# Half of the expert sums of token tiles three to five as three fp32r products, and four remainder subtractions moved to GpSimd

## The chip, the cores and the metric

The kernel runs on one core of a Trainium2 chip. The metric is device time of one execution in microseconds. Three executions of the kernel before took 260.84, 261.81 and 261.72 us, median 261.72 us. The profile is of one further execution of 259.86 us, whose first and last instructions lie 258.1 us apart (the span). The engines are named as in the profile: PE (TensorE; PEld is its weight load), DVE (VectorE), ACT (ScalarE), POOL (GpSimd), SP (the DMA queue's own).

## The reference

One layer of a vision transformer on 16 images of 37 tokens (592 tokens, 256 features), all in float32:

```python
h = tokens(x)                                   # patches @ W + b, class token, positions
h = h + attention(layernorm(h)) @ w_o           # 16 heads, rotary, causal inside an image
hn = layernorm(h)
q = (hn @ w_queries.T).reshape(b, t, 2, 4, 32)  # two halves, four heads
sx, ix = top_k(q[half 0] . keys, 8)
sy, iy = top_k(q[half 1] . keys, 8)
scores, pos = top_k(sx[:, None] + sy[None, :], 8)    # 8 experts per head and token
indices = (ix * 128 + iy)[pos]                  # gather clips them to 4096 experts
ew = silu(hn . down_embed[indices]) * softmax(scores)
experts = sum(ew * up_embed[indices])
mlp = (silu(hn @ w_gate.T) * (hn @ w_up.T)) @ w_down.T
out = h + mlp + experts
```

## The kernel before

Nothing is gathered. The 4096 experts are 32 groups of 128 (`EX = 32`); the kernel computes silu(hn . down_embed) for all of them and all tokens, and then multiplies it by a weight that is zero for the experts that a token did not choose. It goes through these stages, each engine with its own instruction list in the order of the code, and semaphores between the lists:

1. Embedding, attention and the two layernorms (0 to about 81 us). Tokens stand in six groups of up to 111 rows. For the last groups, `hidden(gi)` on DVE (L645) adds the attention output to h, `rstd` on POOL (L346, L348) and `hidden_norm(gi)` on DVE (L542) normalise it, PE transposes it (`hidden_T`, L882), and ACT copies it out twice, as float32 and as fp32r (`hn_copy`, L454). PE's `project(gi)` (L1008) waits for ACT's copy of the attention output (L476) and for the `hidden` of the group before. In the same stretch ACT rounds the gate and up matrices to fp32r (`gated_copy`, L417) and DVE subtracts to get what the rounding left out (`gated_rest`, L660). The queries (L1041) follow.
2. Dense experts (about 89.5 to 162 us). A float32 product is built here from three fp32r products: high part by high part, high by low, low by high (L1107; the embedding at L892 does the same). POOL makes the high and low parts of the expert matrix two groups at a time (`de_hi` L379, `de_lo` L381). Beside it DVE does the top-k selection. The gate and up products (L1080) come after the fourth expert group and need all four results of `gated_rest` (semaphore `gated_lo`).
3. Routed experts (from 164 us). Tokens stand in five tiles j = 0 to 4, four of 128 tokens and one of 80, and each tile in rounds of up to 32 tokens, 19 rounds in all (0 to 3 are tile 0, 16 to 18 the last tile). For round n, `build_slots(n)` on DVE writes one-hot matrices with the softmax weights (L707, L710, L714) into one of `RING = 5` slots; `one_hot(n)` on PE (L1164, 32 products) turns them into weights per expert in PSUM; DVE multiplies them onto the silu values in place (L862, the "round product"), which signals `g_ready`. When all rounds of a tile are done, `experts(j, lo, hi, n_g)` on PE (L1145) sums over the expert groups lo to hi, with the 128 or 80 tokens as stationary operand and the 256 columns of `ue` as moving operand, in plain float32. `opened(j)` (L1133) opens the sum with the mlp's product, and `finish(j)` on DVE (L850) adds the residual. PE does the rounds of tile j between the quarters of the expert sum of tile j - 1.

The order on PE and DVE is written out by hand. DVE builds slots ahead of the rounds: before the routed stage rounds 0 to 4, after round 3 the rounds 5, 6 and 7, and from round 4 on one build after each round product, four rounds ahead. `weights(IC, TILES, 2)` (L799 to L818), which the last tile's slots need, stands after round 9.

Of the kernel before, what the change touches and what calls it, by code (L numbers as in the profile page):

```python
# [38 lines left out]
Q = 4  # L39
# [14 lines left out]
SPLITS = 4  # L54
FIRST = TT // ROUND
EPS = 1e-5
WSCALE = float(2 ** 14)
# [31 lines left out]
def vit_tower(nc, patches, w_tok, pos_rows, add_rows, w_qkv, w_o, wq_t, keys_pairs, down_t, up_e,  # L89
              gate_t, up_t, wdown_t, consts, out):  # L90
    ctx = ExitStack()
    with ctx:
# [31 lines left out]
        resid = rows[:, :].rearrange("p (j d) -> p j d", j=TILES)  # L124
        actT = sb("actT", [128, IC, T])
        de = sb("de", [128, 2, DC, 256])
        de_hi = sb("de_hi", [128, SPLITS, DC, 256], F32R)
# [39 lines left out]
        vT = slots[:, DC * T:3 * DC * T].rearrange("p (k b two s) -> p k b two s", k=DC, b=B, two=2)  # L167


        ue_flat = ue[:, :, :].rearrange("p e n -> p (e n)")  # L170
# [100 lines left out]
        pe_s, sil_ready = sem("pe_s"), sem("sil_ready")  # L271
        lg_ready, lg_exp, slots_ready = sem("lg_ready"), sem("lg_exp"), sem("slots_ready")
        pe_p, g_ready, pe_out, fin_ready = sem("pe_p"), sem("g_ready"), sem("pe_out"), sem("fin_ready")

# [62 lines left out]
        def _(pool):  # L337
# [22 lines left out]
            def probabilities(gi):  # L360
# [5 lines left out]
                                        ALU.mult).then_inc(prob_ready, 1)  # L366

            for i in range(EX // 2):
                if i == 2:

                    probabilities(0)
                    for gi in range(NG):
                        if gi + 1 < NG:
                            probabilities(gi + 1)
                        rstd(NG + gi, gi)
                pool.wait_ge(ld_de[i % 2], 16 * (i // 2 + 1))
                if i >= SPLITS:
                    pool.wait_ge(pe_s, 2 * (i - SPLITS + 1))
                nc.gpsimd.tensor_copy(de_hi[:, i % SPLITS], de[:, i % 2]).then_inc(split_ready, 1)  # L379
                pool.wait_ge(split_ready, 2 * i + 1)  # L380
                nc.gpsimd.tensor_tensor(de_lo[:, i % SPLITS], de[:, i % 2], de_hi[:, i % SPLITS].bitcast(F32),  # L381
                                        ALU.subtract).then_inc(split_ready, 1)

        @block.scalar
        def _(act):
# [114 lines left out]
            for j, seg in enumerate(SEGS):  # L500
# [8 lines left out]
                if j < IC:  # L509
                    act.wait_ge(pe_gate, j + 1)  # L510
                    if j >= 2:
                        act.wait_ge(gu_done, j - 1)
                    nc.scalar.activation(halves(sg[j % 2]), ps[:, 2:4, 0:HALF], ACT.Silu).then_inc(gate_act, 1)
            act.wait_ge(lg_ready, 2)
            nc.scalar.activation(ex[:, IC:TILES], ex[:, IC:TILES], ACT.Exp).then_inc(lg_exp, 1)

        @block.vector
        def _(dve):
# [8 lines left out]
            def behind():  # L527

                dve.wait_ge(*newest[0])
# [124 lines left out]

            def gated_rest(u):

                dve.wait_ge(act_gated, u + 1)
                raw, hi, lo = ((gate_raw, gate_hi, gate_lo), (up_raw, up_hi, up_lo))[u // 2]
                behind()
                chain(nc.vector.tensor_tensor(lo[:, u % 2, :], raw[:, u % 2, :], hi[:, u % 2, :].bitcast(F32),  # L660
                                              ALU.subtract), gated_lo)

            values(0)
# [6 lines left out]
            for gi in range(1, NG):  # L670
                softmax_back(gi)
                if gi + 1 < NG:
                    softmax_front(gi + 1)
                if gi >= 2:
                    hidden_norm(gi - 2)
                if gi + 1 == NG:
                    gated_rest(0)
                    gated_rest(1)
                hidden(gi - 1)
            hidden_norm(NG - 2)  # L680
            hidden(NG - 1)
# [160 lines left out]
            def finish(j):  # L842
# [4 lines left out]
                if j >= 2:  # L847
# [4 lines left out]
                      fin_ready)  # L852

            for i, (j, t0, w) in enumerate(rounds):
                dve.wait_ge(pe_p, i + 1)
# [15 lines left out]
                if t0 + w == valid(j) and j >= 1:  # L871
                    finish(j - 1)
# [3 lines left out]
        def _(pe):  # L876
# [259 lines left out]
            def experts(j, lo, hi, n_g):  # L1136

                v = valid(j)
                acc = ps[0:Q * v, 4 + j % 2, 0:D]
                if lo == 0:  # L1140
# [118 lines left out]
```

## Time and profile before

| | |
|---|---|
| three executions | 260.84, 261.81, 261.72 us; median 261.72 us |
| profiled execution | 259.86 us, span 258.1 us |
| PE busy | 231.5 us (90%) |
| DVE busy | 173.3 us (67%) |
| ACT busy | 64.2 us (25%) |
| POOL busy | 55.0 us (21%) |
| L1145, expert sums on PE | 320 instructions, 73.2 us |
| L862, round products on DVE | 19 instructions, 22.7 us |

A busy PE is not PE at its peak, because matmuls overlap: the spacing of a run of matmuls says more than the length that one is given. A plain float32 matmul stands as two instructions in the trace, an fp32r one as one. The chain of waits is followed back from the last instruction, at each step to what released it, so its rows are the work on which the end depends.

### The profile page before, as it was taken

Reading aid. Unit: us, or ns where it says so; the run is one execution under the profiler, and the core shown is the slowest. Engines: PE = TensorE matmul, PEld = TensorE weight load, DVE = VectorE, ACT = ScalarE, POOL = GpSimd, SP = SyncE. Lnnn points to the kernel's source line nnn. Section 1 sums busy time; section 2 is a strip of 40 time slices with the busy share of each in tenths; the row PEclk is TensorE's granted clock in tenths of the full one; section 3 lists DMA queues with packets and bytes.
Section 4 is the critical chain, followed back from the end, with each engine's and each line's share of the span. In section 5 each row is a group of like instructions: output and inputs, shape, how many; then the busy total and the mean of one; then the engine's idle time right before and its main releaser. Section 6 shows DMA issues by size and latency. Waiting matters only on the chain.

```text
span 258.1 us, 5540 instructions
## 1 busy us (share of the span) xinstructions
PE 231.5 (90%) x2308; PEld 195.8 (76%) x2308; DVE 173.3 (67%) x455; ACT 64.2 (25%) x118; POOL 55.0 (21%) x71
## 2 busy tenths in 40 slices
PE   0897974789976899999999999979999999999996
PEld 0896653768752499999998999868888888888763
DVE  0938199767786339999999999899978574321000
ACT  3801118324463242424235543300000000000000
POOL 5014137023442522415142530000000000000000
PEclk9999999999996899999999999999999999999999
DMA  7980000050101272161134420300000000000000
GB/s 239 388 259 0 0 1 0 6 162 20 32 27 52 83 226 73 39 197 52 44 93 155 142 100 3 98 0 3 0 23 3 20 3 0 23 0 3 20 0 13
DMA packets 14808, 16.77 MB, mean 65 GB/s; under 512 B 848, under 2 KB 13248, under 8 KB 14784
## 3 DMA queue, kind: packets, MB, share of 16 engines
q1 hardware_dynamic: 13776, 15.44, 18.8%
q10 hardware_dynamic: 1008, 0.99, 1.2%
q8 instruction: 18, 0.29, 0.5%
q14 instruction: 6, 0.05, 0.1%
HBM read 15.22 MB, written 1.21 MB: 64 GB/s over the span
## 4 chain that ended last, share of the span: by engine, by line
PE 49%; DVE 42%; issue 3%; ACT 2%; ACTq 1%; POOL 1%; DVEq 0%
PE ps L1145 28%; DVE topi L729 5%; DVE top L726 4%; PE ps L892 3%; PE ps L967 3%; PE ps L1164 3%; PE ps L1041 2%; DVE big L582 2%; DVE pick L766 2%; PE ps L1133 2%; DVE big L862 2%; DVE xn L542 2%; DVE topf L735 2%; PE ps L917 2%; DVE besti L746 2%
## 5 line engine op out<-in xcount | busy, mean ns | idle before, releaser
L1145 PE MATMUL ps<-ue,big 128*128 128x256 f32 (+1 forms) x320 | 73.2, 384 | 1.4 <-DVE big L862 1.4
L1145 PEld LDWEIGHTS ps<-ue,big 128*128 128x128 f32 (+1 forms) x320 | 57.0, 182 | 12.6 <-issue 1.8
L1107 PE MATMUL ps<-hn_hi,de_hi 128*128 128x296 f32 x128 | 38.8, 303 | 0.5 <-DVE actT L781 0.5
L1107 PE MATMUL ps<-hn_lo,de_hi 128*128 128x296 f32 x128 | 38.4, 300 | 0.0
L1107 PE MATMUL ps<-hn_hi,de_lo 128*128 128x296 f32 x128 | 38.3, 299 | 0.0
L862 DVE TENSOR_TENSOR big<-ps,big 128x1024 f32<-128x1024 f32 (+1 forms) x19 | 22.7, 1197 | 19.3 <-PE ps L1164 17.9
L507 ACT ACTIVATE big<-ps 128x592 f32<-128x592 f32 x32 | 21.1, 666 | 39.7 <-PE ps L1107 39.7
L1107 PEld LDWEIGHTS ps<-hn_hi,de_hi 128*128 128x128 f32 x128 | 24.0, 188 | 2.4 <-issue 1.3
L1107 PEld LDWEIGHTS ps<-hn_hi,de_lo 128*128 128x128 f32 x128 | 24.2, 189 | 0.0
L1107 PEld LDWEIGHTS ps<-hn_lo,de_hi 128*128 128x128 f32 x128 | 24.0, 188 | 0.0
L381 POOL TENSOR_TENSOR de_lo<-de,de_hi 128x512 fp32r<-128x512 f32 x16 | 21.4, 1337 | 1.3
L379 POOL CAST de_hi<-de 128x512 fp32r<-128x512 f32 x16 | 10.6, 663 | 40.2 <-PE ps L1107 37.2
L850 DVE SCALAR_TENSOR_TENSOR xn<-ps,rows 128x256 f32<-128x256 f32 (+1 forms) x5 | 2.1, 423 | 22.5 <-PE ps L1145 22.5
L892 PE MATMUL ps<-gate_hi,patch_hi 128*111 128x256 f32 (+1 forms) x24 | 7.5, 312 | 7.6 <-DVE patch_lo L550 7.6
L1164 PEld LDWEIGHTS ps<-late,slots 64*128 64x128 f16 x592 | 9.8, 94 | 5.2 <-issue 4.5
L714 DVE TENSOR_TENSOR late<-eqx,wsel 128x1024 f16<-128x1024 f16 (+1 forms) x19 | 13.2, 693 | 0.7
L726 DVE MAX8 top<-ps 128x8 f32<-128x128 f32 x40 | 8.9, 286 | 6.0 <-PE ps L1067 5.1
L710 DVE TENSOR_TENSOR slots<-iota_rep,packT 128x1024 f16<-128x1024 f16 (+1 forms) x19 | 12.7, 671 | 0.0
L1164 PE MATMUL ps<-late,slots 64*128 64x64 f16 x592 | 11.7, 190 | 0.0
L729 DVE FIND_INDEX8 topi<-top,ps 128x8 uint32<-128x128 f32 x40 | 10.9, 290 | 0.0
L892 PE MATMUL ps<-wtok_lo,patch_hi 128*111 128x256 f32 (+1 forms) x36 | 10.6, 295 | 0.0
L1008 PE MATMUL ps<-big 128*111 128x256 f32 (+1 forms) x24 | 7.5, 439 | 3.2 <-ACT big L476 2.2
(131 smaller groups left out, 374.8 us busy)
## 6 DMA issues: line engine op xcount, KB each, us to landing
de<-in_down_t SPq DMA_DIRECT2D x16, 256.0 KB, 2.8
ue<-in_up_e SPq DMA_DIRECT2D x4, 1024.0 KB, 6.3
big<-in_patches SPq DMA_DIRECT2D x6, 296.0 KB, 5.3
big<-in_w_tok ACTq DMA_DIRECT2D x6, 128.0 KB, 5.8
big<-in_w_qkv SPq DMA_DIRECT2D x1, 768.0 KB, 8.5
h_scratch<-big SPq DMA_DIRECT2D x5, 111.0 KB
downT<-in_wdown_t SPq DMA_DIRECT2D x1, 512.0 KB, 8.6
slots<-in_gate_t SPq DMA_DIRECT2D x1, 512.0 KB, 4.2
```

What stands on the lines that cost most here:

```text
L379: nc.gpsimd.tensor_copy(de_hi[:, i % SPLITS], de[:, i % 2]).then_inc(split_ready, 1)
L381: nc.gpsimd.tensor_tensor(de_lo[:, i % SPLITS], de[:, i % 2], de_hi[:, i % SPLITS].bitcast(F32), ALU.subtract).then_inc(split_ready, 1)
L507: nc.scalar.activation(halves(sil[:, e, :]), ps[:, dense_bank(e):dense_bank(e) + 2, 0:HALF], ACT.Silu).then_inc(sil_ready, 1)
L710: chain(nc.vector.tensor_tensor(R[:, s_i, 0:c], iota_rep[:, :, :].unsqueeze(1).broadcast_to([128, c, 128, 2]), by_pairs(packT[:, j, 1, t0: ...
L714: chain(nc.vector.tensor_tensor(A[:, s_i, 0:c], eqx[:, 0:c].unsqueeze(2).broadcast_to([128, c, 2 * QL, EX, 2]), wsel[:, j, t0 // 2:t0 // 2 ...
L726: chain(nc.vector.max(top[:, p, hh, :], simv[:, hh // 2, hh % 2]))
L729: chain(nc.vector.max_index(topi[:, p, hh, :], top[:, p, hh, :], simv[:, hh // 2, hh % 2]), sim_read if hh == FH - 1 else dve_chain)
L862: chain(nc.vector.tensor_tensor(dst, pv, dst, ALU.mult), g_ready)
L892: last = mm(ps[0:r, gi, 0:D], cells[:, k, own], w, start=(k == 0 and m == 0), stop=(k == KC_TOK - 1 and m == 2))
L1107: last = mm(ps[:, dense_bank(e) + a, 0:HALF], half[:, (e // 2) % SPLITS, k, own], src[:, k, a * HALF:(a + 1) * HALF], start=(n == 0), stop ...
L1145: last = mm(acc, sil[:, e, j * 128:j * 128 + Q * v], ue[:, e, :], start=False, stop=(e == EX - 1))
L1164: last = mm(ps[:, bank + i, QL * EX * t:QL * EX * (t + 1)], R[own, n % RING, t // 2, :, t % 2], A[own, n % RING, t // 2, QL * a:QL * (a + ...
```

## The change

Expert groups 0 to 15 (`SPLIT_E = EX // 2`) of tiles 2, 3 and 4 (`SPLIT_FROM = 2`) are summed by three fp32r products each instead of one float32 product. The other 16 groups of these tiles and all of tiles 0 and 1 stay. This needs high and low parts of both operands:

- of `ue`, groups 0 to 15: ACT writes `ue_hi` in eight parts of 128x512 after the dense stage. `ue_lo` is `ue - ue_hi`: parts 0 to 2 by POOL once the first round product is done, parts 3 to 7 by DVE, one in each of the rounds 5 to 9 (`up_rest`).
- of the weighted silu values: for each of the eleven rounds 8 to 18 ACT copies 16 groups, 128x16x4x8, to `w_hi`, and DVE subtracts in place (`weighted_rest`). `w_hi` lies in the columns of tiles 0 and 1 of the silu buffer, so ACT waits until those are summed.

`ue_hi` and `ue_lo` lie where the dense stage's matrices were. DVE builds one round less ahead (rounds 5 and 6 after round 3, then i + 3), and `weights(IC, TILES, 2)` moves from round 9 to round 12. Apart from that, `gated_rest` goes from DVE to POOL, all four after the last `hidden_norm` and ahead of the third `de_hi`.

```diff
 # POOL
+                    pool.wait_ge(hn_ready, NG)
+                    for u in range(2 * DC):
+                        gated_rest(u)
...
+            pool.wait_ge(g_ready, 1)
+            for c in range(POOL_PARTS):
+                pool.wait_ge(ue_top, c + 1)
+                nc.gpsimd.tensor_tensor(up_part(ue_lo, c), up_part(ue, c), up_part(ue_hi, c).bitcast(F32),
+                                        ALU.subtract).then_inc(ue_pool, 1)
 # ACT
+            act.wait_ge(pe_s, EX)
+            act.wait_ge(ld_ue, 16 * 4)
+            for c in range(SPLIT_E // 2):
+                nc.scalar.copy(up_part(ue_hi, c), up_part(ue, c)).then_inc(ue_top, 1)
             act.wait_ge(lg_ready, 2)
...
+            for i in range(SPLIT_FROM * FIRST, len(rounds)):
+                j = rounds[i][0]
+                act.wait_ge(pe_out, j - 1)
+                act.wait_ge(g_ready, i + 1)
+                nc.scalar.copy(of_round(w_hi(j), i), weighted(sil, i)).then_inc(w_top, 1)
 # DVE
-                if gi + 1 == NG:
-                    gated_rest(0)
-                    gated_rest(1)
...
-            gated_rest(2)
             hidden_norm(NG - 1)
-            gated_rest(3)
...
                 chain(nc.vector.tensor_tensor(dst, pv, dst, ALU.mult), g_ready)
+                last = t0 + w == valid(j)
+                if j >= SPLIT_FROM and last:
+                    weighted_rest(i)
                 if i == FIRST - 1:
-                    for ahead in range(RING, FIRST + RING - 1):
-                        build_slots(ahead)
-                elif FIRST <= i < len(rounds) - RING + 1:
-                    build_slots(i + RING - 1)
-                if i == 9:
+                    build_slots(RING)
+                    build_slots(RING + 1)
+                elif FIRST <= i < len(rounds) - 3:
+                    build_slots(i + 3)
+                if j >= SPLIT_FROM and not last:
+                    weighted_rest(i)
+                if FIRST < i <= FIRST + SPLIT_E // 2 - POOL_PARTS:
+                    up_rest(i - FIRST - 1 + POOL_PARTS)
+                if i == 12:
                     weights(IC, TILES, 2)
 # PE, experts(j, lo, hi, n_g)
                     pe.wait_ge(g_ready, n_g)
+                    if j >= SPLIT_FROM:
+                        pe.wait_ge(w_rest, n_g - SPLIT_FROM * FIRST)
+                if j == SPLIT_FROM and lo < SPLIT_E:
+                    pe.wait_ge(ue_pool, POOL_PARTS)
+                    pe.wait_ge(ue_dve, -(-hi // 2) - POOL_PARTS)
                 for e in range(lo, hi):
-                    last = mm(acc, sil[:, e, j * 128:j * 128 + Q * v], ue[:, e, :], start=False, stop=(e == EX - 1))
+                    if j < SPLIT_FROM or e >= SPLIT_E:
+                        last = mm(acc, sil[:, e, own], ue[:, e, :], start=False, stop=(e == EX - 1))
+                        continue
+                    mm(acc, w_hi(j)[:, e, :], ue_hi[:, e, :], start=False, stop=False)
+                    mm(acc, w_hi(j)[:, e, :], ue_lo[:, e, :], start=False, stop=False)
+                    mm(acc, sil_r[:, e, own], ue_hi[:, e, :], start=False, stop=False)
```

In the changed kernel the lines have other numbers. On DVE at the end of attention, L660 is `gated_rest`, L645 is `hidden` (L701 in the changed kernel), and L688 the first `hn_lo`. Before:

```order
L660 TENSOR_TENSOR gate_lo<-slots,gate_hi 128x512 x2
L645 TENSOR_TENSOR big<-ps,big 111x256
L534 BN_STATS stats<-big 111x6
L536 BN_AGGR mv<-stats 111x2
L542 TENSOR_SCALAR xn<-big,mv,rs 111x256
L645 TENSOR_TENSOR big<-ps,big 37x256
L534 BN_STATS stats<-big 37x6
L536 BN_AGGR mv<-stats 37x2
L660 TENSOR_TENSOR up_lo<-slots,up_hi 128x512
L542 TENSOR_SCALAR xn<-big,mv,rs 37x256
L660 TENSOR_TENSOR up_lo<-slots,up_hi 128x512
L688 TENSOR_TENSOR hn_lo<-rows,hn_hi 128x2x555
```

And in the changed kernel, the same place on DVE:

```order
L701 TENSOR_TENSOR big<-ps,big 111x256
L590 BN_STATS stats<-big 111x6
L592 BN_AGGR mv<-stats 111x2
L598 TENSOR_SCALAR xn<-big,mv,rs 111x256
L701 TENSOR_TENSOR big<-ps,big 37x256
L590 BN_STATS stats<-big 37x6
L592 BN_AGGR mv<-stats 37x2
L598 TENSOR_SCALAR xn<-big,mv,rs 37x256
L731 TENSOR_TENSOR hn_lo<-rows,hn_hi 128x2x555
```

The four subtractions are gone from this list, two of them from ahead of `hidden`.

On DVE in round 8 up to the product of round 9, before (L862 is the round product, the three rows behind it are one `build_slots`):

```order
L862 TENSOR_TENSOR big<-ps,big 128x4x32x8
L707 TENSOR_TENSOR eqx<-iota_rep,packT 128x256
L710 TENSOR_TENSOR slots<-iota_rep,packT 128x1024
L714 TENSOR_TENSOR late<-eqx,wsel 128x1024
L862 TENSOR_TENSOR big<-ps,big 128x4x32x8
```

And in the changed kernel, where L917 is the round product, L900 `weighted_rest` and L906 `up_rest`:

```order
L917 TENSOR_TENSOR big<-ps,big 128x4x32x8
L750 TENSOR_TENSOR eqx<-iota_rep,packT 128x256
L753 TENSOR_TENSOR slots<-iota_rep,packT 128x1024
L757 TENSOR_TENSOR late<-eqx,wsel 128x1024
L900 TENSOR_TENSOR sil_r<-big,sil_r 128x16x4x8
L906 TENSOR_TENSOR ue_lo<-ue,ue_hi 128x512
L917 TENSOR_TENSOR big<-ps,big 128x4x32x8
```

Two subtractions of 512 elements now stand between one round product and the next. In rounds 11 and 15, the last of their tiles, `weighted_rest` stands directly behind the round product, ahead of the build.

## Rows read from the trace of the kernel before

**Rows 1.** Page, part 2: busy tenths in 40 slices of 6.45 us.

```profile
PE   0897974789976899999999999979999999999996
```

**Rows 2.** Chain of waits, expert stage: start us, length us, what, count.

```profile
169.80 3.69 PE ps L1145 x16
178.22 0.59 PE ps L1164 x32
205.97 3.65 PE ps L1145 x16
224.66 4.51 PE ps L1145 x20
241.72 13.83 PE ps L1145 x64
```

**Rows 3.** Chain of waits around the end of attention.

```profile
76.88 0.70 DVE gate_lo L660
...
78.48 0.44 DVE big L645
...
81.20 0.62 PE ps L882 x2
82.48 5.24 PE ps L1041 x8
```

**Rows 4.** PE by stretch: us, busy (count), granted clock, DMA, GB/s.

```profile
81.00:85.00 4.00, 3.12 (x5) 0.50 0.47 141
```

**Rows 5.** Timeline of DVE, expert stage: start us, length us, what.

```profile
174.93 1.23 DVE L862 TENSOR_TENSOR big<-ps,big 128x1024 f32<-128x1024 f32 x1
176.26 0.29 DVE L707 TENSOR_TENSOR eqx<-iota_rep,packT 128x256 f16<-128x256 f16 x1
...
177.99 1.23 DVE L862 TENSOR_TENSOR big<-ps,big 128x1024 f32<-128x1024 f32 x1
...
186.96 0.42 DVE L850 SCALAR_TENSOR_TENSOR xn<-ps,rows 128x256 f32<-128x256 f32 x1
...
194.63 0.19 DVE L799 TENSOR_REDUCE den<-ex 128x4 f32<-128x32 f32 x1
...
196.54 1.23 DVE L862 TENSOR_TENSOR big<-ps,big 128x1024 f32<-128x1024 f32 x1
```

**Rows 6.** Chain of waits: embedding products (window 11:25), first dense products.

```profile
10.92 5.67 PE ps L892 x48
...
89.75 3.33 PE ps L1107 x24
```

**Rows 7.** Groups by line and form: what, count | busy us, mean ns.

```profile
L660 DVE TENSOR_TENSOR gate_lo<-slots,gate_hi 128x512 fp32r<-128x512 f32 x2 | 1.4, 692 | 0.2
...
L381 POOL TENSOR_TENSOR de_lo<-de,de_hi 128x512 fp32r<-128x512 f32 x16 | 21.4, 1337 | 1.3
...
L417 ACT CAST gate_hi<-slots 128x512 fp32r<-128x512 f32 x2 | 1.2, 620 | 0.0
```

**Rows 8.** Timeline of the same stretch, other engines.

```profile
78.08 0.22 ACT L476 COPY big<-ps 128x74 f32<-128x74 f32 x1
...
79.05 1.89 PE L1008 MATMUL ps<-big 128*37 128x256 f32 x4 [1.04 <-DVE big L645]
...
88.61 0.48 DVE L688 TENSOR_TENSOR hn_lo<-rows,hn_hi 128x74 fp32r<-128x74 f32 x1 [2.62 <-ACT hn_hi L454]
```

**Rows 9.** Timeline, POOL and DVE side by side.

```profile
32.14 3.20 DVE L582 TENSOR_TENSOR big<-ps,con 128x592 f32<-128x592 f32 x4 [4.80 <-PE ps L917]
...
36.23 2.77 POOL L357 TENSOR_TENSOR big<-slots,con 128x592 f32<-128x592 f32 x2 [9.39 <-DVE slots L589]
...
36.94 3.21 DVE L582 TENSOR_TENSOR big<-ps,con 128x592 f32<-128x592 f32 x4
...
98.44 1.29 POOL L381 TENSOR_TENSOR de_lo<-de,de_hi 128x512 fp32r<-128x512 f32 x1
...
98.51 1.30 DVE L735 CAST topf<-topi 128x128 f16<-128x128 uint32 x1
```

More of the change, by code:

```diff
@@ L55 @@
 FIRST = TT // ROUND
+SPLIT_E = EX // 2
+SPLIT_FROM = 2
+POOL_PARTS = 3
 EPS = 1e-5
@@ L125, in vit_tower @@
         actT = sb("actT", [128, IC, T])
+        dense_base = nc.sbuf_base
         de = sb("de", [128, 2, DC, 256])
@@ L167, in vit_tower, with w_hi, of_round, weighted @@
         vT = slots[:, DC * T:3 * DC * T].rearrange("p (k b two s) -> p k b two s", k=DC, b=B, two=2)
+        ue_hi = nc.alloc_sbuf_tensor_at("ue_hi", [128, SPLIT_E, D], F32R, offset=dense_base)
+        ue_lo = nc.alloc_sbuf_tensor_at("ue_lo", [128, SPLIT_E, D], F32R, offset=dense_base + 4 * SPLIT_E * D)
+        sil_r = nc.alloc_sbuf_tensor_at("sil_r", [128, EX, T], F32R, offset=big_base)
+        def w_hi(j):
+            at_j = (j - SPLIT_FROM) % 2 * 128
+            return sil_r[:, 0:SPLIT_E, at_j:at_j + Q * valid(j)]
+        def of_round(tile, i):
+            t0, w = rounds[i][1:]
+            return tile.rearrange("p e (q t) -> p e q t", q=Q)[:, :, :, t0:t0 + w]
+        def weighted(tile, i):
+            j = rounds[i][0]
+            return of_round(tile[:, 0:SPLIT_E, j * 128:j * 128 + Q * valid(j)], i)
+        def up_part(tile, c):
+            return tile[:, 2 * c:2 * c + 2, :]
         ue_flat = ue[:, :, :].rearrange("p e n -> p (e n)")
@@ L272, in vit_tower @@
         lg_ready, lg_exp, slots_ready = sem("lg_ready"), sem("lg_exp"), sem("slots_ready")
+        ue_top, ue_pool, ue_dve, w_top, w_rest = (
+            sem("ue_top"), sem("ue_pool"), sem("ue_dve"), sem("w_top"), sem("w_rest"))
         pe_p, g_ready, pe_out, fin_ready = sem("pe_p"), sem("g_ready"), sem("pe_out"), sem("fin_ready")
@@ L366, in probabilities, with gated_rest @@
                                         ALU.mult).then_inc(prob_ready, 1)
+            def gated_rest(u):
+                pool.wait_ge(act_gated, u + 1)
+                raw, hi, lo = ((gate_raw, gate_hi, gate_lo), (up_raw, up_hi, up_lo))[u // 2]
+                if u == 2:
+                    pool.wait_ge(gated_lo, 2)
+                nc.gpsimd.tensor_tensor(lo[:, u % 2, :], raw[:, u % 2, :], hi[:, u % 2, :].bitcast(F32),
+                                        ALU.subtract).then_inc(gated_lo, 1)
             for i in range(EX // 2):
@@ L513, in _ @@
                     nc.scalar.activation(halves(sg[j % 2]), ps[:, 2:4, 0:HALF], ACT.Silu).then_inc(gate_act, 1)
+            act.wait_ge(pe_s, EX)
+            act.wait_ge(ld_ue, 16 * 4)
+            for c in range(SPLIT_E // 2):
+                nc.scalar.copy(up_part(ue_hi, c), up_part(ue, c)).then_inc(ue_top, 1)
             act.wait_ge(lg_ready, 2)
             nc.scalar.activation(ex[:, IC:TILES], ex[:, IC:TILES], ACT.Exp).then_inc(lg_exp, 1)
+            for i in range(SPLIT_FROM * FIRST, len(rounds)):
+                j = rounds[i][0]
+                act.wait_ge(pe_out, j - 1)
+                act.wait_ge(g_ready, i + 1)
+                nc.scalar.copy(of_round(w_hi(j), i), weighted(sil, i)).then_inc(w_top, 1)
         @block.vector
@@ L653, in hidden_norm @@
                 scaled(NG + gi, r, h[0:r, gi, :], xn[0:r, gi % 2, :], hn_ready)
[L655 to L661, printed above, removed]
             values(0)
@@ L852, in finish, with weighted_rest, up_rest @@
                       fin_ready)
+            def weighted_rest(i):
+                dve.wait_ge(w_top, i - SPLIT_FROM * FIRST + 1)
+                chain(nc.vector.tensor_tensor(weighted(sil_r, i), weighted(sil, i),
+                                              of_round(w_hi(rounds[i][0]).bitcast(F32), i), ALU.subtract), w_rest)
+            def up_rest(c):
+                dve.wait_ge(ue_top, c + 1)
+                chain(nc.vector.tensor_tensor(up_part(ue_lo, c), up_part(ue, c), up_part(ue_hi, c).bitcast(F32),
+                                              ALU.subtract), ue_dve)
             for i, (j, t0, w) in enumerate(rounds):
@@ L862, in _ @@
                 chain(nc.vector.tensor_tensor(dst, pv, dst, ALU.mult), g_ready)
+                last = t0 + w == valid(j)
+                if j >= SPLIT_FROM and last:
+                    weighted_rest(i)
                 if i == FIRST - 1:
-                    for ahead in range(RING, FIRST + RING - 1):
-                        build_slots(ahead)
-                elif FIRST <= i < len(rounds) - RING + 1:
-                    build_slots(i + RING - 1)
-                if i == 9:
+                    build_slots(RING)
[7 more added lines that the diff above has]
+                if i == 12:
                     weights(IC, TILES, 2)
-                if t0 + w == valid(j) and j >= 1:
+                if last and j >= 1:
                     finish(j - 1)
@@ L1139, in experts @@
                 acc = ps[0:Q * v, 4 + j % 2, 0:D]
+                own = slice(j * 128, j * 128 + Q * v)
                 if lo == 0:
```

## The prediction

> **What bounds the kernel now.** I read the page first: over 40 slices PE is at nine tenths or more from the fifteenth to the last but one, with one exception, so the last 160 us are mostly PE's own [rows 1]. Then the chain of waits. From 169.80 us to the end it is PE alone: the expert sums, each quarter of eight groups in 3.65 us, a round's one-hot products in 0.59 us, and the last tile in 13.83 us [rows 2]. Whatever PE does faster there shortens the kernel, as long as nothing that PE waits for becomes late. Earlier, at the end of attention, the chain goes through DVE and through the two subtractions of `gated_rest` at 76.88 us, then PE's transpose at 81.20 and the queries [rows 3]; PE has half its clock from 81 to 85 us, the 1.2 GHz level [rows 4]. Last the timeline of DVE in the routed stage: a round product comes 1.33 us ahead of the next instruction (174.93 to 176.26), a build takes 1.73 us (176.26 to 177.99) [rows 5]. A round of PE is 3.65 + 0.59 = 4.24 us [rows 2], so DVE uses 3.06 us of each and has some 1.2 us to spare. The change spends that.
>
> **PE in the routed stage.** Before, 16 instructions take 3.65 us, 0.228 us each, so a group of two costs 0.456 us; in the last tile 13.83 us / 32 = 0.432 us [rows 2]. What an fp32r product of 256 columns costs is in the embedding: 48 in 5.67 us, 0.118 us each, with at most 111 tokens as stationary operand. The dense products have the full 128 stationary columns, but 296 moving ones: 24 in 3.33 us, 0.139 us, which by columns (256/296) is 0.120 us [rows 6]. The two agree, so I take 0.120, with 0.118 and 0.139 as ends. Three products are then 0.360 us. Tiles 2 and 3 gain 16 x 0.096 = 1.54 us each, tile 4 gains 16 x 0.072 = 1.15 us, together 4.23 us (4.5 at 0.118, 1.5 at 0.139). The Trainium skill ("TensorE: Matmul & The Clock Gate", LDWEIGHTS) gives a weight load as columns divided by 1.2, which is 107 ns for 128 columns and would hide behind 256 moving columns; by it the sum would be the one at 0.118. No row here has 128 stationary beside 256 moving columns in fp32r.
>
> **DVE in the routed stage.** Each added subtraction has 512 elements a partition. The same operation with contiguous operands is 0.692 us, two of them take 1.60 us from 76.88 to 78.48 [rows 3, 7], so 0.80 us with the handover. `weighted_rest` reads and writes runs of eight; the round product does that too and takes 1.23 us for 1024 elements [rows 5], one element per cycle like the contiguous one, so I take 0.80 us for it as well. The upper end is 1.31 us, as for a DVE operation that meets a held port (below). Nothing before shows less than 0.69.
>
> Now step through DVE from round 4 on. The one-hot products of round 4 end at 169.80 + 3.69 + 0.59 = 174.08 us [rows 2]; DVE now has two builds instead of three ahead of this and is there in time. Until the last remainder of tile 2 (round 11): 8 products x 1.33 + 7 builds x 1.73 + 5 `up_rest` and 4 `weighted_rest` x 0.80 + one `finish` (0.42 us plus handover, 0.5) + one wait for ACT's copy, where product and remainder stand back to back (0.62 us [rows 7] plus two handovers of 0.1, 0.82) = 31.3 us, so 205.4 us. PE comes for it at 205.97 us [rows 2]: 0.6 us in hand. Until the last remainder of tile 3 (round 15): 12 products 15.96, 11 builds 19.03, 13 remainders 10.4, two `finish` 1.0, two waits for ACT 1.64, and `weights`, 194.63 to 196.54 us [rows 5], 1.91; sum 49.9 us, so 224.0 us, and 224.1 at PE. PE itself came at 224.66 us [rows 2] and would now come 1.54 us earlier, at 223.12. So PE waits 1.0 us there, the first wait of this stage: tile 2 gives back 1.0 of its 1.54 us. DVE is saturated from 174 to 224 us, and every 0.1 us on the 13 remainders costs 1.3 us. Behind that it has room: the last remainder (round 18) is due near 235 us, PE wants it near 239. The stage gains 4.23 - 1.0 = 3.2 us.
>
> **ACT and POOL in the routed stage.** ACT is idle there but for one small exponential: eight copies of 0.62 us [rows 7] run from about 163 to 168 us, ahead of anything that needs them. POOL's three subtractions of 1.34 us [rows 7] run beside the first round products, from about 166 to 170 us. Those products are on the path to PE's first expert sum, but read PSUM and SBUF, and such operations were not slowed by POOL: four of them took 3.20 us alone and 3.21 us beside POOL's multiplies [rows 9]. I count nothing; were POOL late, DVE's next build would lose up to 1.3 us and has 0.9 us of room (three builds fitted until 174.93, two are there now).
>
> **The end of attention.** Without the two subtractions `hidden` can start at 76.88 instead of 78.48 us [rows 3]. But `project` at 79.05 us waits for that and for ACT's copy, which ends at 78.30 us [rows 8]. So it starts at about 78.35, 0.7 us earlier; the transpose at 81.20 [rows 3] came 0.26 us after `project`'s end (79.05 + 1.89 = 80.94) because DVE's xn was late, and that is now early, so 0.7 to 0.95. I take 0.8 us for everything that follows. The third subtraction stood in a wait for POOL, the fourth ahead of an `hn_lo` that had time. The other ends: nothing, or 0.8 + 1.6 us if PE keeps its full clock (second rival).
>
> POOL now does four subtractions of 1.34 us [rows 7] from about 82.3 us (an estimate: the last group's small steps of DVE and POOL take some 2 us behind `project`, which now ends at 80.2) to 87.7, then the third and fourth split of expert matrices, until about 91.6. PE wants the four results and the third split after four expert groups, each half of a 24-product row, 3.33 / 2 = 1.67 us, from 89.75 us [rows 6]: at about 95.6 even if it starts 0.8 earlier. That cover is 4 us deep. The risk is the port. DVE and POOL do hold each other up: a cast of 128 elements on DVE, begun 0.07 us after a subtraction of POOL, lasted 1.30 us, until POOL was done (99.81 and 99.73 us) [rows 9]. The second `hn_lo` (0.48 us at 88.61 [rows 8]) releases the dense stage, ends at 89.09, 0.6 us ahead of the first product's row [rows 6], and now comes about when POOL is at its fourth subtraction: held for a whole one it costs up to 0.7 us, which would eat the gain of this stretch. The Trainium skill ("SBUF — State Buffer", Who interferes with whom) says that a DVE operation with two SBUF inputs contends with a POOL operation that reads SBUF, and that whoever starts first blocks the other; by it `hn_lo` can be held, and the sum would be 3.3 instead of 4.0 us. I take it as in time, since POOL's fourth should be at its end by 87.8.
>
> **Sum.** 3.2 + 0.8 = 4.0 us. From the profiled execution of 259.86 us (span 258.1) that is 255.9; it was 1.86 us below the median of the runs, from which it is 257.7 us. I forecast 257.3 us for a median.
>
> **Rivals.**
> 1. A small gain: the full 128 stationary columns hold a product at 0.139 us, and `hn_lo` is held by POOL. PE then gains 1.5 us and does not wait at tile 3; the front gains nothing: 261.7 - 1.5 = 260.2 us. For it: no row has this shape. Against it: the scaled dense row agrees with the embedding's [rows 6].
> 2. A larger gain: PE keeps its clock at the end of attention because it waits less. Eight query products at full speed would be 8 x 2 x 0.228 = 3.65 us (twice the columns of an expert instruction) instead of 5.24 us [rows 2, 3], 1.6 us less: 257.3 - 1.6 = 255.7 us, with `project` faster too 255. Against it: most of the idle time ahead of 78 us is unchanged.
> 3. DVE becomes the bound (slower). If each of the 13 remainders costs 1.4 us with its handover, DVE is ready for tile 3 8 us later, at 232 us; PE waits 9 us and gains 4.2, and with 0.8 from the front the kernel is slower by some 4 us: 265.5 us. It turns from faster to slower where a remainder costs 0.31 us more than I took, 1.1 us. If only the eight strided ones reach 1.33 us, it is about even, 261.8 us. For it: the saturated DVE, and these operations are all new in shape. Against it: the round product's one element per cycle in the same runs of eight [rows 5], and POOL has nothing to do after 170 us.
> 4. fp32r here not faster at all, as if each product ran at the float32 pace. Against it: the embedding's rows are one record a product [rows 6]. Far slower if it were so.
>
> **Chances and range.** My forecast 0.63, the small gain 0.13, the larger gain 0.10, DVE the bound 0.07 for slower and 0.06 for even, fp32r not faster 0.01. What a measurement can tell from no change is about 0.5%, 1.3 us; half of the small gain counts as no change. So faster 0.63 + 0.10 + 0.07 = 0.80, within 0.13, slower 0.07 (the last rival rounded in). The range goes from the larger gain, 254.5, to the small one, 260.4 us.
>
> **What would show it.** The expert rows of tiles 2 to 4 split into L1216 to L1218 with three instructions every 0.36 us; the last tile takes about 12.7 instead of 13.83 us. Between rounds 5 and 15 DVE has no idle time, and PE's one new wait, about 1 us, is for L900 ahead of tile 3. L900 and L906 take 0.69 us. `project` comes 0.7 us earlier, the dense stage 0.8. I am wrong if L900 takes over 1 us, if PE waits at tile 2 as well, if the products stand 0.139 us apart, or if the first dense product does not move.

## The result and the profile after

Four executions of the changed kernel took 256.32, 252.40, 257.63 and 252.43 us, median 254.38; before, four took 260.84 to 261.91, median 261.76 us. The median is 7.4 us lower, where 4 were forecast, and lies just below the range of 254.5 to 260.4. A fifth, which that median leaves out, took 251.99 us, and four more executions of the same kernel 251.65, 251.88, 251.48 and 257.51 us. These nine fall into two groups by the clock that PE was granted over the execution: six at 251.5 to 252.4 us with a mean of 1.0, three at 256.3 to 257.6 us with 0.98 to 0.987, as all those of the kernel before have. The median of four lies between the groups, where no execution does. The first group against the kernel before gives 0.9645 [0.9614, 0.9675], in the repetition 0.9659 [0.9604, 0.9715]. I have a profile of each group: A of 251.65 us (span 249.5), B of 256.32 us (span 254.2).

PE by stretch (us, busy and count, granted clock, DMA share, GB/s), profile A:

```profile
78.00:82.00 4.00, 2.81 (x9) 1.00 0.25 69
82.00:86.00 4.00, 3.32 (x15) 1.00 0.30 100
```

and profile B:

```profile
78.00:82.00 4.00, 2.63 (x25) 0.80 0.11 33
82.00:86.00 4.00, 4.00 (x6) 0.50 0.45 136
```

B has the stretch at half clock (0.50, the level of 1.2 GHz) that the kernel before has [rows 4]; A has none and stays at 2.4 GHz. What hangs on it stands in the timeline of PE, profile A (the bracket is the idle time before and its releaser):

```profile
78.32 1.06 PE L1070 MATMUL ps<-big 128*37 128x256 f32 x4 [0.34 <-ACT big L523]
79.56 0.38 PE L944 MATMUL ps<-con,xn 111*128 111x111 f32 x2 [0.19 <-DVE xn L598]
```

`project` starts at 78.32 instead of 79.05 us [rows 8], 0.73 us earlier, and waits for ACT, not for DVE. It also takes 1.06 instead of 1.89 us, 0.83 less, and PE's idle time ahead of it is 0.34 instead of 1.04 us. Then the chain of waits. Before:

```profile
49.40 1.07 PE ps L949 x8
...
95.12 1.17 DVE topi L729 x5
...
98.51 1.30 DVE topf L735
...
164.44 1.24 DVE big L862
...
255.58 0.42 DVE xn L850
```

profile A:

```profile
49.35 1.07 PE ps L1011 x8
...
80.62 3.71 PE ps L1103 x8
...
86.37 3.33 PE ps L1169 x24
...
159.66 1.24 DVE big L917
...
240.06 6.92 PE ps L1214 x32
247.00 0.42 DVE xn L893
```

and profile B:

```profile
50.02 1.07 PE ps L1011 x8
...
81.40 6.58 PE ps L1103 x8
...
90.00 3.31 PE ps L1169 x24
...
164.32 1.24 DVE big L917
```

The queries take 3.71 instead of 5.24 us [rows 3], 1.53 less (6.58 in profile B). Three points divide the span: the first dense product at 86.37 (before 89.75 [rows 6]), the first round product at 159.66 (before 164.44 us), the last instruction at 247.00 (before 241.72 + 13.83 = 255.55 [rows 2], 255.58 by its own row). So of 8.6 us, 3.38 come before the dense stage, 1.40 in it and 3.8 in the routed stage. Executions don't begin alike: the eight products at 49.40 us (L949, L1011 in the changed kernel) stand at 49.35 in A and 50.02 in B. Counted from there, the first dense product came 3.33 us earlier in A and only 0.37 us earlier in B.

The routed stage, chain of waits, profile A, tile 2's first quarter:

```profile
200.60 0.59 PE ps L1237 x32
201.19 0.31 PE ps L1216
201.50 0.12 PE ps L1217
...
204.22 0.59 PE ps L1237 x32
...
218.05 0.59 PE ps L1237 x32
...
225.31 2.16 PE ps L1214 x10
227.46 0.34 PE ps L1237 x16
227.81 4.95 PE ps L1214 x22
```

24 products in 204.22 - 201.19 = 3.03 us, where a quarter took 3.65 [rows 2]. The first, behind the one-hot products, lasts 0.31 us, 0.2 more than the others at 0.12. Float32 has the same start: ten instructions that follow others of their kind take 2.16 us, 0.216 each; 22 behind one-hot products take 4.95, which is 22 x 0.216 + 0.2.

The groups by line and form (what, count | busy us, mean ns | idle before), `topf` in the kernel before and then three of profile A:

```profile
L735 DVE CAST topf<-topi 128x128 f16<-128x128 uint32 x5 | 4.5, 902 | 0.2
...
L900 DVE TENSOR_TENSOR sil_r<-big,sil_r 128x512 fp32r<-128x512 f32 x10 | 6.9, 688 | 3.0 <-ACT sil_r L571 3.0
L906 DVE TENSOR_TENSOR ue_lo<-ue,ue_hi 128x512 fp32r<-128x512 f32 x5 | 3.4, 684 | 0.0
L778 DVE CAST topf<-topi 128x128 f16<-128x128 uint32 x5 | 1.6, 321 | 0.2
```

The remainders last what `gated_rest` lasted, strided or not. `topf`, DVE's cast of the indices that the top-k found, was not touched by the change, and fell from a mean of 902 ns to 321.

DVE's timeline in rounds 8, 12 and 15, profile A:

```profile
183.70 1.23 DVE L917 TENSOR_TENSOR big<-ps,big 128x1024 f32<-128x1024 f32 x1
...
185.96 0.69 DVE L757 TENSOR_TENSOR late<-eqx,wsel 128x1024 f16<-128x1024 f16 x1
186.57 0.68 DVE L900 TENSOR_TENSOR sil_r<-big,sil_r 128x512 fp32r<-128x512 f32 x1
187.17 0.68 DVE L906 TENSOR_TENSOR ue_lo<-ue,ue_hi 128x512 fp32r<-128x512 f32 x1
187.96 1.23 DVE L917 TENSOR_TENSOR big<-ps,big 128x1024 f32<-128x1024 f32 x1
...
201.23 1.23 DVE L917 TENSOR_TENSOR big<-ps,big 128x1024 f32<-128x1024 f32 x1 [0.64 <-PE ps L1237]
...
216.08 0.69 DVE L900 TENSOR_TENSOR sil_r<-big,sil_r 128x512 fp32r<-128x512 f32 x1 [0.74 <-ACT sil_r L571]
```

`late` begins at 185.96 and lasts 0.69 us, to 186.65; the remainder's row begins at 186.57, and the next at 187.17, 0.60 us on. In these rows an instruction that doesn't wait for the one ahead starts before that has ended. The last remainder for tile 3 ends at 216.77; PE's first product for that tile is at 218.05 + 0.59 = 218.64 in its chain of waits, so the forecast wait of 1.0 us is a reserve of 1.87. DVE had more room than that: ahead of the product of round 12 it waited 0.64 us for PE.

### The profile page after: what moved, and what is told of

Same layout as the page of the kernel before. It is cut to its first block, busy times and chain, and to the rows that moved or that the text cites. A ratio compares the mean times of both kernels' runs of the same rounds, so it can differ in the third digit from the quotient of the medians.

```text
span 254.2 us, 5690 instructions
## 1 busy us (share of the span) xinstructions
PE 228.8 (90%) x2356; PEld 197.2 (78%) x2356; DVE 179.9 (71%) x467; ACT 75.0 (30%) x137; POOL 64.4 (25%) x78
## 4 chain that ended last, share of the span: by engine, by line
PE 49%; DVE 42%; issue 3%; ACT 2%; ACTq 1%; POOL 1%; DVEq 0%
PE ps L1214 20%; DVE topi L772 5%; PE ps L954 4%; DVE top L769 4%; PE ps L1029 3%; PE ps L1237 3%; PE ps L1103 3%; PE ps L1216 3%; DVE big L638 2%; PE ps L1217 2%; PE ps L1218 2%; DVE pick L809 2%; PE ps L1195 2%; DVE big L917 2%; DVE xn L598 2%
## 5 line engine op out<-in xcount | busy, mean ns | idle before, releaser
L1214 PE MATMUL ps<-ue,big 128*128 128x256 f32 (+1 forms) x224 | 51.6, 384 | 1.1 <-DVE big L917 1.1
L1214 PEld LDWEIGHTS ps<-ue,big 128*128 128x128 f32 (+1 forms) x224 | 40.4, 185 | 8.2 <-issue 1.5
L917 DVE TENSOR_TENSOR big<-ps,big 128x1024 f32<-128x1024 f32 (+1 forms) x19 | 22.7, 1197 | 7.1 <-PE ps L1237 5.7
L571 ACT CAST sil_r<-big 128x512 fp32r<-128x512 f32 (+1 forms) x11 | 6.6, 600 | 58.1 <-DVE big L917 58.1
L1216 PE MATMUL ps<-ue_hi,sil_r 128*128 128x256 f32 (+1 forms) x48 | 14.1, 293 | 0.0
L1217 PE MATMUL ps<-ue_lo,sil_r 128*128 128x256 f32 (+1 forms) x48 | 13.5, 280 | 0.0
L1218 PE MATMUL ps<-ue_hi,sil_r 128*128 128x256 f32 (+1 forms) x48 | 13.5, 280 | 0.0
```

Source lines behind the costliest of these rows:

```text
L1214: last = mm(acc, sil[:, e, own], ue[:, e, :], start=False, stop=(e == EX - 1))
L1216: mm(acc, w_hi(j)[:, e, :], ue_hi[:, e, :], start=False, stop=False)
L1217: mm(acc, w_hi(j)[:, e, :], ue_lo[:, e, :], start=False, stop=False)
L1218: mm(acc, sil_r[:, e, own], ue_hi[:, e, :], start=False, stop=False)
```

## The experiments

Beside the two edits of the change, three things could have made the unexpected 4 us: PE's clock, the moved subtractions themselves, and what they do to the top-k on DVE. The first two runs take the change apart.

**Only the moved subtractions.** The `gated_rest` part of the diff on the kernel before; experts stay in float32.

> The kernel before with one part of the change: the four gate and up remainders written by GpSimd; the expert sums stay plain float32. Theory A (the clock): the move itself gains nothing lasting, 0 to 0.3 us, in an execution that has the half-clock stretch near 81 to 87 us; in an execution without that stretch the kernel is 3.5 to 4 us faster, about 257.9, and some executions are without it. Theory B (the move pays by itself): 0.7 to 0.9 us faster in every execution, with the half-clock stretch in all of them.

Measured: eight executions, median 255.47 us: three at 260.80 to 260.85 us with a clock of 0.979, five at 254.89 to 255.55 us with 0.999 to 1.0. Ratio of the latter group 0.9766 [0.9735, 0.9797]. So the two groups come from this edit, and together with the full clock it is worth 6 us. At half clock it is under 1 us by the medians, but that is not the 0.8 us that I had forecast: in the profile, of such an execution, the queries took 6.24 us, and the first dense product stands 0.4 us later than before, counted from the products at 49 us.

**Only the expert split.** All of the change but `gated_rest`, which stays on DVE.

> The changed kernel with the four gate and up remainders back on DVE, where they were; the expert sums in three fp32r products stay. Theory A: 3.6 to 4.0 us faster than before in every execution, about 257.9, and the half-clock stretch stays in all of them, as before. Theory B: 3.2 to 3.6 us, and single executions that are some 4 us faster still, if what makes them fast lies in the routed stage.

Measured: 256.67 us (256.13 to 258.10), ratio 0.9843 [0.9809, 0.9878], clock 0.98 to 0.987 in every execution; by the medians 4.8 us lower, more than either theory had. From the first round product to the last instruction it takes 252.20 - 164.85 = 87.35 us in the chain of waits, the changed kernel 247.00 - 159.66 = 87.34, the kernel before 91.14. The routed stage is the split's alone, 3.8 us.

**The kernel before, with PE kept busy.** 18 bfloat16 products of 256 columns into a bank of PSUM that nobody reads, in PE's idle time:

```diff
...
+                else:
+                    pe.wait_ge(sc_sub, NG)
+                    keep_busy(3)
                 attend(gi)
+                if gi + 2 >= NG:
+                    keep_busy(3)
                 project(gi)
+                if gi + 2 == NG:
+                    keep_busy(2)
             hidden_T(NG - 2)
+            keep_busy(5)
```

> The kernel before with 18 small bf16 products (128 columns stationary, 256 moving) added on PE in the waits of the last two attention groups and ahead of the queries; their results are not used. Theory A: the half-clock stretch goes away in all or most executions, and the kernel is 3 to 4 us faster, about 258. Theory B: the clock does not hang on this waiting; no change, or up to 0.5 us slower from the added products.

Measured: 258.82 us (258.37 to 259.25), ratio 0.9913 [0.9884, 0.9942], clock 1.0 in every execution. Its chain of waits:

```profile
82.55 3.71 PE ps L1041 x8
...
88.29 3.32 PE ps L1121 x24
...
162.97 1.24 DVE big L862
```

The queries take 3.71 us as in profile A, and nothing else was changed: the clock is worth 2.7 us by the medians. By the two profiles it is 1.75 us, counted from the products at 49 us (49.69 here) to the first dense product: the 1.53 of the queries and 0.2 of the transposes. The profile before is of an execution with 0.987, and executions with 0.987 took 259.6 to 261.7 us, those with 0.98 took 261.5 to 262.0, so the median holds executions with a lower clock than the profiled one. From dense product to round product it is 74.68 us as before (164.44 - 89.75 = 74.69), so the 1.4 us there isn't the clock's.

**The changed kernel with the same products.**

> The changed kernel with the same 18 small products in the same places. Theory A: every execution runs as the fastest ones of the changed kernel do, 252.0 to 252.6 us, with a granted clock of 1.0. Theory B: times spread between 252 and 257.6 us as those of the changed kernel do.

Measured: 252.34 us, all six executions between 251.72 and 252.87 with a clock of 1.0; ratio 0.9658 [0.9627, 0.9688]. At full clock the products add nothing that can be told, and the group at 256 to 258 us is gone. This is the version to keep.

**Moved subtractions with the same products.**

> The kernel before with the gate and up remainders on GpSimd and the 18 small products on PE; the expert sums stay plain float32. Theory A (two effects: the clock, and GpSimd's later splits no longer holding up DVE's casts in the top-k): clock 1.0 throughout, about 255 us, the stretch from the first dense product to the first round product 73.3 us instead of 74.7, and the topf cast at 0.3 to 0.4 us in the mean instead of 0.9. Theory B (the clock and an earlier hidden alone): about 258 us, that stretch 74.7 us, the cast at 0.9 us.

Measured: 256.11 us (255.10 to 256.31), ratio 0.9832 [0.9788, 0.9875], clock 1.0, `topf` with a mean of 315 ns: 2.7 us below the kernel before with the same products. Its dense stage starts at 86.45 us against 88.29, 1.6 us earlier from the products at 49 us (49.44 and 49.69), and lasts 73.24 us against 74.68. Against this run the changed kernel with the products is 3.8 us lower. So by the medians clock 2.7, moved subtractions 2.7, split 3.8: 9.2 us of 261.5. But this run was taken beside executions of the kernel before with a median of 260.57 us and the other two beside 261.51, so the first two shares are good to a microsecond at best. Within the profiles it is clock 1.75, moved subtractions 1.6 ahead of the dense stage and 1.4 in it, split 3.8: 8.6 us, as between the kernel before and profile A.

**The kernel before, with PE kept busy and idle POOL work.** Four subtractions on POOL where the change has its own, results unused; DVE keeps `gated_rest`:

```diff
+                    pool.wait_ge(hn_ready, NG)
+                    pool.wait_ge(act_gated, 2)
+                    for n in range(4):
+                        pool.wait_ge(pool_chain, 1 + 2 * NG + n)
+                        nc.gpsimd.tensor_tensor(spare[:, :], ..., ALU.subtract).then_inc(pool_chain, 1)
```

> The kernel before with the 18 small products, the remainders staying on DVE, and four subtractions of 128x512 on GpSimd in the place where the change puts the remainders; their result is not used. They only make GpSimd's third split late. Theory A: the topf cast falls from 0.9 to about 0.3 us, the stretch from the first dense product to the first round product from 74.7 to about 73.3 us, and the time from 258.8 to about 257.5. Theory B (what counts is the work taken from DVE): 258.8 us or a little slower, the cast at 0.9 us.

Measured: 261.63 us (260.90 to 262.01), ratio 1.0041 [1.0017, 1.0064]; `topf` kept a mean of 898 ns. The expectation missed. POOL and DVE, which had kept its subtractions, held each other up, and the dense stage with them. Timeline of both, then the chain of waits:

```profile
85.17 6.60 POOL L381 TENSOR_TENSOR spare<-gate_hi 128x512 f32<-128x512 f32 x4 [0.58 <-DVE xn L549]
...
85.20 1.80 DVE L667 TENSOR_TENSOR up_lo<-slots,up_hi 128x512 fp32r<-128x512 f32 x1
86.92 3.59 DVE L695 TENSOR_TENSOR hn_lo<-rows,hn_hi 128x1110 fp32r<-128x1110 f32 x2
```

```profile
89.40 1.22 issue
90.61 3.49 PE ps L1128 x24
...
99.54 1.30 DVE topf L742
```

Four subtractions took 6.60 us, not 4 x 1.34, and DVE's beside them 1.80 instead of 0.70 and 3.59 us for the two `hn_lo` (1.30 and 0.48 in profile A). The second ends at 90.51, and 0.1 us later PE starts: by the times, its idle 1.22 us are this wait. From the products at 49 us (50.51 here) the first dense product is 1.5 us later than without the POOL work. Eight of the ten executions also show a clock of 0.993, so that not all of the 2.8 us between the medians need be POOL's. The dense stage and the top-k slid along with POOL, so `topf` again met a subtraction. The run doesn't tell whether that meeting costs the time.

**POOL's sixth split held until the first top-k front is done.** The next run does so without any new work, on the kernel before with PE kept busy:

```diff
                 if i >= SPLITS:
                     pool.wait_ge(pe_s, 2 * (i - SPLITS + 1))
+                if i == 5:
+                    pool.wait_ge(sim_read, 2)
```

> The kernel before with the 18 filler products (258.8 us, granted clock 1.0, dense stage to first round product 74.7 us), and one wait more: POOL's sixth high/low split starts only when the top-k front of the first token tile is done, so that DVE's cast `topf` starts before or beside POOL's short cast and not behind POOL's subtraction. No instruction is added or moved. Theory A (what the changed kernel gains between the first dense product and the first round product is that DVE's four `topf` casts no longer meet a POOL subtraction, and the first meeting decides for the later ones): `topf` has a mean near 0.3 us instead of 0.903, the stretch falls from 74.7 to about 73.3 us and the time to about 257.4 us. Theory B (the shorter stretch comes from the moved or faster work itself, not from this meeting): the casts are shorter but the stretch stays at 74.5 to 74.9 us and the time at 258.8 us; or the late split makes PE wait and the time rises.

Measured: 257.15 us (256.87 to 258.21), ratio 0.9865 [0.9831, 0.9900]; 1.7 us below the run without the wait. Timelines of DVE and POOL, without it:

```profile
97.04 1.31 DVE L735 CAST topf<-topi 128x128 f16<-128x128 uint32 x1
108.45 1.00 DVE L735 CAST topf<-topi 128x128 f16<-128x128 uint32 x1
...
96.97 1.29 POOL L381 TENSOR_TENSOR de_lo<-de,de_hi 128x512 fp32r<-128x512 f32 x1
```

and with it:

```profile
97.07 0.23 DVE L737 CAST topf<-topi 128x128 f16<-128x128 uint32 x1
107.51 0.57 DVE L737 CAST topf<-topi 128x128 f16<-128x128 uint32 x1
...
97.19 0.91 POOL L381 CAST de_hi<-de 128x512 fp32r<-128x512 f32 x1 [3.43 <-DVE topi L731]
108.08 1.49 POOL L383 TENSOR_TENSOR de_lo<-de,de_hi 128x512 fp32r<-128x512 f32 x1
```

`topf` starts behind POOL's subtraction in the one and waits until that is over (98.35 and 98.26 us). With the wait it is first and takes 0.23 us, DVE is some 1 us ahead from there, and later casts meet POOL's short cast or get in first, when POOL's instruction is the one that is longer (0.91 instead of 0.61, 1.49 instead of 1.29). One meeting, at 97 us, decides for those behind it. From dense to round product it is now 161.95 - 88.33 = 73.62 us instead of 74.68, 1.06 us less. The rest of the 1.7 us by which the medians differ is not in the profiles, and the two runs were taken beside executions of the kernel before that are 1.0 us apart (260.53 and 261.51). So the meeting is worth 1.06 of the 1.44 us by which the moved subtractions shorten this stretch. What made the other 0.4 us is not shown. Without the wait, the chain of waits between 88 and 165 us is mostly DVE's top-k, and PE's dense products have 4.3% of it; with the wait they have 69.4%. The Trainium skill ("SBUF — State Buffer", Who interferes with whom) says of a DVE instruction in a two-port mode, which a cast can enter, that whoever issues first gets the shared port pair for the whole instruction. The rows agree for a `topf` that comes second, which ends with POOL's instruction; for a POOL instruction that comes second they show only that it is longer, and no row shows in which mode the cast ran.

**Each remainder behind the instruction ahead of it**, in the changed kernel with the added products: `behind()`, a wait for the DVE instruction just ahead, in front of both remainders, which takes away their early start.

> The changed kernel with the 18 small products, and each of DVE's remainders in the routed stage made to wait for the instruction just ahead of it. Theory A (my sum had DVE too slow because a remainder behind a build does not wait for it): a remainder behind a build costs 0.8 us instead of 0.6, DVE is ready for tile 3 some 2.2 us later, PE waits 0.5 to 1.1 us there, and the time goes from 252.3 to about 253. Theory B (DVE has other room): PE does not wait, 252.3 us.

Measured: 251.85 us (251.32 to 252.24), ratio 0.9659 [0.9615, 0.9703]. Round products of rounds 5 and 6 now stand 3.85 us apart (3.66 in the changed kernel, 177.05 to 180.71 in profile B). DVE takes 49.0 us from the product of round 4 (170.22) to the last remainder for tile 3, which ends at 219.24; PE's first product for it is at 219.52 in its chain of waits. PE doesn't wait, so the first theory's time missed, but only 0.3 us of the reserve is left. Its price was right: eleven remainders stand behind another instruction, and 0.2 us each makes 2.1. Of that 0.5 us fell into DVE's wait for PE ahead of round 12, which is gone here, and 1.6 came out of the reserve.

**A second subtraction in each of rounds 8 to 18**, in the changed kernel with the added products, into a tile that nobody reads:

```diff
+                dve.wait_ge(ue_top, 1)
+                behind()
+                chain(nc.vector.tensor_tensor(spare[:, :]..., ue[:, 0:2, :], ue_hi[:, 0:2, :].bitcast(F32), ALU.subtract))
                 dve.wait_ge(w_top, i - SPLIT_FROM * FIRST + 1)
```

> The changed kernel with the 18 filler products (252.3 us), and in each of the eleven rounds 8 to 18 one subtraction of 512 elements more on DVE ahead of the remainder, into a tile that nobody reads. It asks how much DVE has in hand. Theory A (DVE is about 1.8 us ahead of PE at tile 3, as the trace shows: the last remainder of round 15 ends 1.8 us before PE's first product for it): eight such operations up to there cost 0.6 to 0.8 us each, 4.9 to 6.4 us, so PE waits 3.1 to 4.6 us ahead of tile 3 and the time is 255.4 to 257 us; tile 4 adds nothing, since DVE has its rounds done early. Theory B (the operations slip into DVE's idle time as the remainders themselves partly did): PE waits under 1 us and the time stays within 252.3 to 253.3 us. Theory C (DVE is the bound in all rounds, so each of the eleven counts in full): 259 us or more.

Measured: 254.77 us (254.16 to 255.28), ratio 0.9774 [0.9730, 0.9818], 2.4 us above the same kernel without them. Two of the four executions, 255.24 and 255.28 us, show a clock of 0.993; the profile is of one with 1.0. The waits of PE (waiting line, releaser: us, times, longest):

```profile
PE ps L1235 <- DVE sil_r L905: 2.5, 1, 2.5
```

One wait that the same kernel without them does not have, ahead of tile 3, and it is all of the loss: from the first round product to the last instruction it is 249.93 - 160.06 = 89.87 us instead of 87.34. From the product of round 4 (169.74) to the last remainder for tile 3 (221.40) DVE takes 51.66 us, 4.2 more than in profile A (47.43); less the reserve of 1.87 that is 2.4. The mechanism is that of the first theory, the sum smaller: of the eight subtractions up to there six cost 0.8 us each, two, in rounds 11 and 15, lay in the wait for ACT's copy, and 0.5 us fell into DVE's wait for PE ahead of round 12. Past its reserve DVE is the bound of this stage.

**The changed kernel once more** gave profile A:

> The changed kernel itself, for a profile of an execution without the half-clock stretch. Theory A: with clock 1.0 the first dense product is at 87.5 to 88 us, the first round product at about 161, the topf cast at 0.3 us in the mean, the time 252.0 to 252.5 us. Theory B: first dense product at 87.5 to 88 us, but the stretch behind it as long as in the execution with the half clock, 74.3 us, and what is left of the 4 us lies in the routed stage.

Measured: 251.77 us median, the four times stand at the head. The first theory holds for the cast (321 ns) and, to half a microsecond, for the time; the first dense and the first round product came 1.1 to 1.3 us sooner than it had them.

## Why the prediction was wrong

The direction and both places of the gain were right; the size was off by almost half. By its steps:

- **The end of attention: "I take 0.8 us for everything that follows".** This step failed. `project` came 0.73 us earlier, for the reason given. But the same shift mostly keeps PE's clock at 1.0, and the step took the clock as given. At 1.0 `project` is 0.83 us shorter, so that all of the 1.63 us by which `hidden` starts sooner (76.85 instead of 78.48) reaches the transposes (79.56 instead of 81.20), where the step let 0.7 to 0.95 through; the transposes are 0.22 shorter (0.38 instead of 0.60) and the queries 1.53, and 1.64 + 0.22 + 1.53 = 3.4 us. I had it as the second rival, gave it 0.10, and argued that most of the idle time is unchanged. The run with products in the idle time of the kernel before shows what the clock alone is worth, 1.75 us in the profiles and 2.7 by the medians; the run with the moved subtractions alone shows that the shift brings it in five of eight executions. Nor did the 0.8 us come at half clock: in B the transposes are 1.6 us earlier, counted from the products at 49 us, but the half-clock stretch moved with them and took in all of the queries (6.58 us), and 0.37 us were left. That the changed kernel takes 256.3 to 257.6 us at half clock, about the forecast of 257.3, is in part luck: 0.4 for 0.8 us here, 3.8 for 3.2 us in the routed stage. Why one execution keeps the clock and another not, no run tells: PE's idle time ahead of `project` is 0.34 us in B as in A.
- **A term that was missing.** DVE's casts in the top-k meet POOL. I had the row (98.44 and 98.51 us [rows 9]) and used it only to ask what POOL's new work could delay. That moving POOL and DVE against each other could also end a meeting I did not ask. Behind this lies a reading: I took PE's nine tenths in the slices [rows 1] for its being what bounds the last 160 us, but between 90 and 164 us the chain of waits before is DVE's top-k, with `topf` in it (98.51 us, above), so that a DVE cast that becomes shorter there shortens the kernel. The stretch is 1.4 us shorter in profile A, of which the run with the held split shows 1.06 to be the meeting. In profile B, where the dense stage begins at 90.00, `topf` has a mean of 835 ns and the stretch 74.32 us: this gain came together with the clock here.
- **The fp32r products.** 0.120 us taken, 0.116 to 0.118 found. But I divided the quarter's 3.65 us by its eight groups, and 0.2 us of it are the start behind the one-hot products, which stays: tiles 2 and 3 gained (3.65 - 3.03) x 4 = 2.48 instead of 3.08 us. Tile 4 gained 13.83 - 12.50 = 1.33 (in profile A 48 products from 234.48 to 240.06 us, and 6.92 for the rest) instead of 1.15. Together 3.8 instead of 4.23, and with no wait taken off it 3.8 where the sum had 3.2.
- **The wait of 1.0 us ahead of tile 3** did not come. Durations were right (0.69), the spacing was not: 0.60 where a remainder doesn't wait for the instruction ahead of it, not 0.80. DVE took 47.4 us from the product of round 4 (169.34) to the end of the last remainder of round 15 (216.77), against 49.9 by my sum. With 0.80 enforced it took 49.0. Nor was DVE without idle time from round 5 to 15, as I had it: it waited 0.64 us for PE ahead of round 12.
- **POOL's new work at the front** was harmless, though slower than I took: the first two took 3.49 us, beside the first `hn_lo`. The second `hn_lo` took the 0.48 us of [rows 8] in profile A and 0.69 in B, and ended ahead of the dense stage in both.
- **DVE as the bound** (third rival) did not come, and set in where added work passed the reserve; only the reserve was 1.9 us, and not a wait of 1.0.

## What to carry to other kernels

A stretch at half clock in the profile is a term of the sum and not a background: price it from rows at both levels, and if a shift by a fraction of a microsecond falls into the idle time ahead of it, give it a case with real weight; a few unneeded products on PE, where it waits, kept the clock in five of seven kernels here, at no cost that can be told. A high busy share of an engine doesn't say that it bounds a stage; the chain of waits in that stage does. Where two engines that hold each other up run in a steady pattern, look for the first instruction that met the other's and ask what happens if the change moves one of them past it. And time a chain of DVE instructions by the spacing of rows that stand in the same relation (waiting or not for the one ahead), not by duration plus a fixed handover.

## What the runs showed of the hardware

- With products in its idle time PE kept a mean granted clock of 1.0 in all executions of five of the seven kernels that had them. The other two made PE wait anew, through added work on POOL (1.22 us idle ahead of the dense stage) and on DVE (2.5 us ahead of tile 3), and there eight of ten and two of four executions show 0.993 (the profiles are of executions with 1.0). Without the products, the kernel before and the one with the split alone never kept it; the changed kernel did in six of nine, the one with the moved subtractions alone in five of eight (0.999 to 1.0).
- The first expert product behind the float16 one-hot products takes 0.2 us more than those that follow, in fp32r (0.31 against 0.12) as in float32 (4.95 us for 22 against 2.16 for 10).
- POOL and DVE hold each other up in both orders: a 0.23 us cast of DVE became 1.31 us behind a subtraction of POOL, and POOL's 0.61 and 1.29 us instructions became 0.91 and 1.49 us where DVE's came first.
